# A four-layer gated transformer on one chip: order of key and value tiles, filling products, and GpSimd's share of a ternary weight

**Profile.** The page is one execution under the profiler, slowest core; times in us unless marked ns, Lnnn a source line. Parts: engine busy times, 40 slices in busy tenths (PEclk is TensorE's granted clock), DMA queues, the critical chain, the costliest instruction groups (busy, mean ns, idle before and its releaser), DMA issues. The chain is left out here.

```text
span 480.4 us, 7286 instructions; the slowest of 8 cores (469.3 to 480.4 us)
## 1 busy us (share of the span) xinstructions
PE 369.9 (77%) x2385; PEld 265.9 (55%) x2385; DVE 308.0 (64%) x1199; ACT 226.2 (47%) x498; POOL 62.2 (13%) x51
## 2 busy tenths in 40 slices
PE   0385482599676997899888899999889787577963
PEld 0021240388526896784556899742556665554843
DVE  4688885389883779997375697593264465905053
ACT  1478893388533864923451442141455343121432
POOL 2046309595000000000000000000000004000000
PEclk9999657599975999999999999995989887867698
DMA  8990060140196958459000559990000000000000
GB/s 197 276 294 19 2 224 0 54 122 1 40 310 210 332 141 319 162 199 327 2 0 1 180 218 336 319 318 30 1 1 1 2 0 3 1 0 1 0 1 9
DMA packets 6376, 55.92 MB, mean 116 GB/s; under 512 B 1106, under 2 KB 2370, under 8 KB 3266
## 3 DMA queue, kind: packets, MB, share of 16 engines
q1 hardware_dynamic: 6194, 55.41, 35.1%
q10 hardware_dynamic: 144, 0.05, 0.1%
HBM read 55.35 MB, written 0.10 MB: 115 GB/s over the span
## 5 line engine op out<-in xcount | busy, mean ns | idle before, releaser
L1262 PEld LDWEIGHTS psum<-xn_t,slots 128*128 128x128 f32 x544 | 67.8, 201 | 1.4
L1262 PE MATMUL psum<-xn_t,slots 128*128 128x100 f32 x544 | 67.8, 284 | 0.0
L1278 PE MATMUL psum<-slots,work 128*100 128x256 f32 x208 | 49.2, 381 | 4.3 <-ACT work L1322 3.8
L150 PE MATMUL psum<-ones_b,ident_b 128*128 128x128 bf16 x498 | 39.6, 248 | 11.6 <-PEq L91 11.6
L150 PEld LDWEIGHTS psum<-ones_b,ident_b 128*128 128x128 bf16 x498 | 36.1, 113 | 18.3 <-issue 17.1
L1944 DVE SCALAR_TENSOR_TENSOR work<-work 128x128 f32<-128x128 f32 x200 | 43.3, 286 | 0.1
L530 PE MATMUL psum<-work 128*128 128x361 bf16 x96 | 31.9, 463 | 12.1 <-DVE work L476 10.8
L1278 PEld LDWEIGHTS psum<-slots,work 128*100 128x100 f32 x208 | 32.8, 167 | 13.8 <-ACT work L1322 4.2
L1971 POOL TENSOR_TENSOR work<-work,rows 100x256 f32<-100x256 f32 x1 | 0.7, 725 | 286.7 <-SPq L91 286.7
L262 ACT ACT_TABLE_LOAD x20 | 25.7, 1283 | 20.8 <-PEq L91 19.5
L1637 ACT ACTIVATE work<-psum 128x100 f32<-128x100 f32 (+5 forms) x41 | 16.9, 420 | 28.6 <-PE psum L202 27.6
(11 more groups left out here) (386 smaller groups left out, 776.6 us busy)
## 6 DMA issues: line engine op xcount, KB each, us to landing
slots<-in_f_experts SPq DMA_DIRECT2D x8, 2048.0 KB, 11.9
slots<-in_f_experts SPq DMA_DIRECT2D x8, 1536.0 KB, 8.0
slots<-in_l SPq DMA_DIRECT2D x2, 2048.0 KB, 10.7
slots<-in_l SPq DMA_DIRECT2D x1, 4074.0 KB, 16.3
slots<-in_w SPq DMA_DIRECT2D x1, 3072.0 KB, 13.4
ctx_all_t<-in_l SPq DMA_DIRECT2D x1, 2624.0 KB, 11.4
ctx_all_t<-in_f SPq DMA_DIRECT2D x1, 2560.0 KB, 11.6
slots<-in_f SPq DMA_DIRECT2D x1, 2048.0 KB, 11.3
```

Of the source, the lines that this page charges most:

```text
L150: pe.matmul(c.psum[:, bank, 0:P], c.ident_b[:, :], c.ones_b[:, :], start=True, stop=True)
L1262: last = pe.matmul(c.psum[:, bank, j * S:(j + 1) * S], w[:, k, (f0 + j) * P:(f0 + j + 1) * P], c.xn_t[:, k, :], start=(k == 0), stop=(k == ...
L1278: last = pe.matmul(c.psum[0:S, downs[e % ND], 0:D], h[:, u % RING_H, j, :], w_down[:, f0 + j, :], start=(f0 + j == 0), stop=(f0 + j == FT ...
```

**Old kernel.**

| what | value |
|---|---|
| median of 3 runs | 482.77 us (482.04 to 487.94) |
| profiled execution, its own time | 482.19 us |
| its span, slowest core (core 0) | 480.4 us |
| span of the other cores | 469.3 (core 1) to 480.2 us |
| TensorE busy | 369.9 us (77%) |
| VectorE, ScalarE, GpSimd busy | 308.0, 226.2, 62.2 us |
| attention rounds of layer 0 | 92.4 to 127.6 us; GpSimd's last piece in them ends at 115.66 us |
| mean granted TensorE clock | 0.881 (core 0), 0.907 (core 1) |

**Reference program.**

```python
# layer 0: BitNet linear, used for seven weights; f1 is 1024 x 512
w_scale = max(mean(abs(W)), 1e-5)
qW = sign(W) * (abs(W) > 0.5 * w_scale)
i_scale = max(max(abs(x)), 1e-8) / 127
out = einsum(clip(round(x / i_scale), -128, 127), qW) * (w_scale * i_scale) + b

# layer 1: 8 heads of 64, keys from 361 context rows (192 wide), 64 prompt rows, 100 image rows
k = ctx @ w_k;  v = ctx @ w_v
# layer 2: 16 heads of 64, a null key and a null value ahead of 361 context rows (192 wide)
k, v = split(context @ Wkv)
k = concat([null_k, k]);  v = concat([null_v, v])
out = softmax(q k^T) v @ Wout
# layer 3: top-k attention, films and a convolution by Fourier products, feed-forward; then a BitNet feed-forward
x = x + tanh(g) * layer(layernorm(x))       # for each of the eight parts
```

**Modification.** It does four things. The key and value tiles of layers 1 and 2 all multiply the 128 rows first, and `together` names groups of tiles whose first products are all issued ahead of their second ones. The null values are no longer a product: GpSimd copies them into row 0 of the first two value tiles after ScalarE has taken these out. Blocks of filling products are cut into short ones, each behind a signal of the chain that TensorE waits for. GpSimd makes one piece of f1's signs in the key and value stage of layer 0 and seven in the rounds.

```diff
 def matmul_stage(...,
-                 then=None, turns=None):
+                 then=None, turns=None, together=()):
...
                     if need in NORMS:
-                        pe.wait_ge(normed, NORMS.index(need) + 1)
+                        n = NORMS.index(need) + 1
+                        if turns is not None:
+                            pe.wait_ge(var_ready, n)
+                            turn_over(c, pe, 8, i % BANKS)
+                            pe.wait_ge(std_ready, n)
+                            turn_over(c, pe, 10, i % BANKS)
+                        pe.wait_ge(normed, n)
...
+            group_of = {i: range(lo, hi) for lo, hi in together for i in range(lo, hi)}
+            for i, (_, products, _) in enumerate(tiles):
+                group = group_of.get(i, range(i, i + 1))
+                if i != group[0]:
+                    continue
+                for t in group:
+                    ready(t)
+                depth = len(products)
+                for n in range(depth):
+                    for t in group:
+                        last = multiply(t, tiles[t][1][n])
+                        if n == depth - 1:
+                            last.then_inc(tile_summed, 1)
...
+        def turn_beside(pe):           # in layer_norm
+            turn_over(c, pe, 10)
+            pe.wait_ge(var_ready, 1)
+            turn_over(c, pe, 8)
+            pe.wait_ge(std_ready, 1)
+            turn_over(c, pe, 10)
...
-                turn_over(c, pe, 28)
+                turn_beside(pe)
...
             turn_maxima(pe, ..., c.q_amax[:, 0:1], ...).then_inc(h_all_max, 1)   # l0_feed_forward
+            pe.wait_ge(kept, 6)
+            turn_over(c, pe, 8, 5)
+            pe.wait_ge(h_inv, 1)
+            turn_over(c, pe, 10, 5)
+            pe.wait_ge(h_shifted, 1)
+            turn_over(c, pe, 8, 5)
             pe.wait_ge(h_rounded, 1)
...
-    POOL_CUTS = (3, 5)
+    POOL_CUTS = (1, 7)
...
 def context_rows(i):
-    whole, rest = (0, slice(0, P)), (1, slice(HALF * (i % 2), HALF * (i % 2) + HALF))
-    return (rest, whole) if i % 2 else (whole, rest)
+    return (0, slice(0, P)), (1, slice(HALF * (i % 2), HALF * (i % 2) + HALF))
...
-                    turn_over(c, pe, 12, TURNED)          # attention
+                    for n in range(2):
+                        pe.wait_ge(exp_ready, n + 1)
+                        turn_over(c, pe, 8, TURNED)
+                    pe.wait_ge(inverted, 1)
+                    turn_over(c, pe, 8, TURNED)
...
+    together = [(2, len(tiles))]                           # layer1_xattn, values of the context
...
+    together.append((together[0][1], together[0][1] + OUTS))      # keys of context and prompt
...
+    together.append((len(tiles) - OUTS, len(tiles)))              # keys of the image rows
...
-                         w_kv[...], i == 0, i == 1 and n > 0)      # layer2_xattn, values
+                         w_kv[...], i == 0, i == 1)
-            if n == 0:
-                products.append(((0, 512), w, c.ident[0:1, 0:w], null_v, False, True))
...
+    together = [(1, 1 + outs // 2), (1 + outs // 2, 1 + outs), (1 + outs, 5 + outs)]
+    def null_values(pool, was_taken):
+        for g in range(2):
+            pool.wait_ge(*was_taken(1 + outs + g))
+            pool.tensor_copy(a.v[0:1, 0, g * 8:(g + 1) * 8, :], null_v).then_inc(c.nulls_set, 1)
+        pool.wait_ge(c.nulls_set, 2)
...
             for h in range(H):                            # topk_attention
                 if h % 2 == 0:
-                    turn_over(c, pe, 60, 3)
+                    for n in range(STEPS):                # STEPS = 7
+                        pe.wait_ge(linked_odd, h // 2 * STEPS + n + 1)
+                        turn_over(c, pe, 12, 3)
...
-            turn_over(c, pe, 20, 7)                       # films_and_convolution
+            turn_over(c, pe, 8, 7)
+            pe.wait_ge(linked, 4)
+            turn_over(c, pe, 6, 7)
+            for n in range(4):
+                pe.wait_ge(multiplied, n + 1)
+                turn_over(c, pe, 5, 7)
...
-    matmul_stage(c, "l3_ffn", ..., turns={0: 28, len(tiles) - 1: 6})
+    matmul_stage(c, "l3_ffn", ..., turns={0: 12, len(tiles) - 1: 6})
...
-            turn_over(c, pe, 14)                          # layer3_ffn
+            turn_over(c, pe, 4)
+            for n in range(4):
+                pe.wait_ge(linked, n + 1)
+                turn_over(c, pe, 5)
...
-            turn_over(c, pe, 40, 5)
+            pe.wait_ge(gate_act, 1)
+            turn_over(c, pe, 12, 5)
+            for n in range(6, 9):
+                pe.wait_ge(linked, n)
+                turn_over(c, pe, 10, 5)
+            pe.wait_ge(shifted, 1)
+            turn_over(c, pe, 8, 5)
```

More of the change, by code:

```diff
@@ L169, in matmul_stage, with was_taken @@
             block, (tile_summed, act_took, dve_took, linked, var_ready, std_ready, normed)):
+        def was_taken(i):
+            who = tiles[i][0]
+            return (act_took if who == "act" else dve_took), order[who].index(i) + 1
         if pool_work is not None:
@@ L172, in _ @@
             def _(pool):
[L173 to L178, removed]
+                pool_work(pool, was_taken)
         @block.tensor
@@ L183, in _, with ready @@
                 pe.wait_ge(signal, value)
-            for i, (_, products, _) in enumerate(tiles):
+            def ready(i):
                 if i >= BANKS:
@@ L191, in _, with multiply @@
                     if need in NORMS:
-                        pe.wait_ge(normed, NORMS.index(need) + 1)
+                        n = NORMS.index(need) + 1
[5 more added lines that the diff above has]
+                        pe.wait_ge(normed, n)
                     else:
                         pe.wait_ge(*was_taken(need))
+            def multiply(i, product):
                 bank = c.psum[:, i % BANKS, :]
[L196 to L203, removed]
+                (lo, hi), rows, lhs, rhs, start, stop = product
+                if rhs is None:
+                    ident = c.ident if lhs.dtype == F32 else c.ident_b
+                    dst = bank if lhs.dtype == F32 else bank.bitcast(BF16)
+                    return pe.transpose(dst[0:rows, lo:hi], lhs, ident[0:lhs.shape[0], 0:lhs.shape[0]])
+                return pe.matmul(bank[0:rows, lo:hi], lhs, rhs, start=start, stop=stop)
+            group_of = {i: range(lo, hi) for lo, hi in together for i in range(lo, hi)}
[11 more added lines that the diff above has]
+                            last.then_inc(tile_summed, 1)
         @block.scalar
@@ L1720, in layer1_xattn @@
     tiles += [keys(o, FIXED, KEYS) for o in range(OUTS)]
+    together.append((len(tiles) - OUTS, len(tiles)))
     last_values, = (values(n) for n in range(len(chunks)) if n not in fixed_chunks)
     matmul_stage(c, "l1_qkv", tiles, landed=landed, norms=[(c.x[:, 0, :], c.xn[:, 0, :])], needs=needs,
-                 spare=output_bias, func=ACT.Exp)
+                 spare=output_bias, func=ACT.Exp, together=together)
     def finish(dve, ps):
@@ L1773, in layer2_xattn @@
             products = [((0, 512), w, c.ctx_all[rows, k, lo:lo + w],
-                         w_kv[rows, k, INNER + g * 512:INNER + (g + 1) * 512], i == 0, i == 1 and n > 0)
+                         w_kv[rows, k, INNER + g * 512:INNER + (g + 1) * 512], i == 0, i == 1)
                         for i, (k, rows) in enumerate(context_rows(g))]
-            if n == 0:
-                products.append(((0, 512), w, c.ident[0:1, 0:w], null_v, False, True))
             who = "act"
@@ L1782, in layer2_xattn @@
     last_values = tiles.pop()
+    outs = INNER // P
+    together = [(1, 1 + outs // 2), (1 + outs // 2, 1 + outs), (1 + outs, 5 + outs)]
[4 more added lines that the diff above has]
+        pool.wait_ge(c.nulls_set, 2)
     def round_ffn_weights(dve, link):
@@ L1795, in layer2_xattn @@
                  norms=[(c.x[:, 0, :], rows), (rows, rows)], needs=needs, spare=round_ffn_weights,
-                 func=ACT.Exp)
+                 pool_work=null_values, func=ACT.Exp, together=together)
     def finish(dve, ps):
@@ L1961, in topk_attention @@
     RING_X = 2
+    STEPS = 1 + 2 * (R - 1)
     score_banks = (0, 1, 6, 7)
@@ L2230, in output_bias @@
         link(dve.tensor_tensor(rows, rows, c.row("L3_xattn_b2")[0:S], ALU.add))
-    matmul_stage(c, "l3_ffn", tiles, norms=[(rows, a.z)], needs=needs, func=ACT.Gelu, spare=output_bias, then=ACT.Sqrt, turns={0: 28, len(tiles) - 1: 6})
+    matmul_stage(c, "l3_ffn", tiles, norms=[(rows, a.z)], needs=needs, func=ACT.Gelu, spare=output_bias, then=ACT.Sqrt, turns={0: 12, len(tiles) - 1: 6})
     layer_norm(c, "l3_ln_out", c.xn, c.xn, into=(gate, "L3_xattn_g_norm_out", "L3_xattn_b_norm_out"))
@@ L2404, in setup @@
     c.slot_used = nc.alloc_semaphore("slot_used")
+    c.nulls_set = nc.alloc_semaphore("nulls_set")
     c.stored = nc.alloc_semaphore("out_stored")
```

**Predicted.** The largest term was TensorE's 12.68 us idleness behind GpSimd's pieces in layer 0; layer 2's key and value stage was bound by TensorE. 9.1 + 1.4 + 2.1 + 3 + 1.5 + 3 - 2 = 18 us: 482.8 to about 464.5, range 455 to 473.5.

**Effect.** New time over old: 0.9571, so faster.

| | before | after |
|---|---|---|
| median | 482.81 us (482.04 to 487.94, 4 runs) | 463.96 us (459.92 to 466.4, 4 runs) |
| ratio to before | | 0.9571, 95% interval 0.9517 to 0.9626 |
| span by core, profiled execution | 469.3 to 480.4 us | 450.4 to 461.2 us |
| median of the eight spans | 479.4 us | 453.1 us |

What follows compares the result with a forecast made beforehand.

Steps and rivals of the forecast that it cites:

- GpSimd's pieces: Layer 0's key and value stage: with one GpSimd piece there, the next stage starts about 9.1 us earlier; the rounds absorb the rest.
- Faster products behind the shorter gap: Behind layer 0's key and value stage: the shorter gap keeps TensorE faster, its eight products (2.82 us) gaining 1.4 us.
- Null products: Layer 2's key and value stage: replacing two null products by GpSimd copies off the path saves 2.1 us at full clock.
- Clock in layer 2's values: Layer 2's values: the clock falls at the one-row products; if it stays up, about 4 us, of which 3 counted.
- Grouping: Key and value tiles of layers 1 and 2: grouping products of 64 rows gives about 1.5 us over five groups.
- Fillers: Filling products behind signals: 3 us back from low clock in layers 0 and 3, 2 us lost where fillers end late.

**Why the prediction was right, and where a step of it was wrong.**

The prediction gave 464.5 us (455 to 473.5), and the kernel took 463.96. Its terms add up to 18.1 us and not to 18, which would have given 464.7. The main cause of the measured gain is two removals. One is the wait at the end of layer 0's key and value stage for two of GpSimd's three pieces; the other is the two one-row products for the null values in layer 2. With these two alone in the old kernel the time fell to 470.73 us (ratio 0.9734, interval 0.9703 to 0.9765), 12.9 of some 20.7 us. Put back alone in the changed kernel, GpSimd's three and five pieces brought the stage from 20.32 back to 29.33 us on every core, and the null products brought the values of layer 2 from 7.63 to 14.17 us or more on seven cores of eight. The fillers behind signals add 7.1 us (ratio 0.9586 with them, 0.9734 without them, with the old order of tiles in both). The order of the key and value tiles adds nothing that can be measured (0.9586 without it, 0.9571 with it).

- **GpSimd's pieces: 9.1 us forecast, 9.0 measured** in the stage (29.33 to 20.32 us), on every core. The seven pieces fit in the rounds as forecast: these take 35.5 us with five pieces and with seven. The step held because the row that ended last in the stage was read, and then the slack of the stage that took the work.
- **Faster products behind the shorter gap, 1.4 us: no gain came of them, and here the reasoning failed.** The eight products behind the wait at the end of layer 0's key and value stage took 2.82 or 2.83 us on every core before; after, 2.83 on four cores and 2.23 to 2.72 on the four others, with TensorE idle for 3.66 us ahead of them on core 0. But two instructions of VectorE, 1.29 and 2.35 us, run beside them and end 3.68 us after the first product on every core. The next stage's first product came 5.01 us after it before, and after the change 5.00 us on all cores with faster products and one other, 4.64 on the other three. VectorE ends last in that stage, which the prediction had left out, and faster products could not shorten it.
- **Null products, 2.1 us at full clock: mis-sized.** They cost 3.35 us on the core that kept its clock with them put back (10.98 against 7.63 us). Their own time was read, but not that the first of them separates two 64-row products which otherwise run side by side, about 1.05 us; the rest, 0.2, is the slower spacing of products at each further change of row count.
- **Clock in layer 2's values, 3 us: right cause, too small.** The stretch took 16.10 us on seven cores and 11.26 on the eighth before, so the clock was worth 4.8 us on those seven. With one-row products put back into the changed kernel, the clock fell in the values on seven of eight cores; with 128-row products in their place it fell there on none. The prediction had 4 us and counted 3. What it did not have is that part of this comes back: on the eighth core layer 2's attention took 41.30 us before, on the seven others 39.11 to 39.17, so 2.2 of the 4.8 us were lost again behind the values.
- **Grouping, 1.5 us: 2.45 in the stretches, none in the metric.** It gained in layer 1's stage (1.26) and layer 2's keys (0.90), but in the values only 0.29, as with the null products gone the old order overlaps its 64-row products too.
- **Fillers, 3 gained and 2 lost: mis-sized most.** They gave 7.1 us of the metric, after all losses, against 1 forecast. The films with the convolution and the first half of the feed-forward in layer 3 went from 18.08 to 14.92 and from 7.88 to 5.72 us at the median: the feed-forward's products ran at full clock on all eight cores, against one before, the first of the films' on five, against one. Of the 2 us of loss only 0.67 in layer 1's attention and 0.2 us in the stretch from the second half of layer 3's feed-forward to the last one (12.38 to 12.57) are found.
- **From sum to metric: a step that was missing.** The stretches add up to 26 us on the median core, the metric fell by 19 to 21. Before, seven of eight cores of the profiled execution ended within 1.5 us of each other; after, the clock falls at places that differ by core, and the eight end between 450.4 and 461.2 us. Layer 2's attention, whose work was little changed, takes between 37.4 and 41.3 us on different cores of the changed kernel, and 42.09 at the median with the two removals alone; layer 2's feed-forward went from 12.77 to 14.11 us. So a part of the gain was given back to half-rate clock elsewhere, and the underrated terms and this loss about cancelled. That the time came out within 0.6 us of the forecast is luck; that it fell for the two largest reasons named is not.

What stays open is why the clock falls longer in layer 2's attention on some cores than on others; no experiment isolated it. Open too is whether it is the single row or the zeros of the null product that bring the clock down in the values, and why one core of eight kept it, before the change and with the null products put back. Nor was each of the fillers tried alone, so that what each is worth is known only from its stretch.

**What to carry to other kernels.**

A helper engine's work costs what it adds behind the last other engine of its stage: find a stage with slack at its end and move the work there. A product of one row is not cheap on TensorE: here it took 1.05 us, as long as one of 128 rows in its place, it broke the overlap of two half-height products, and on seven cores of eight the clock was at half for what followed; here a copy by an idle engine was better. Where the clock is at stake, read all cores: one that differs is a free experiment, and the slowest of eight decides, so a gain of the median core can be only in part a gain of the kernel (26 us against 19 to 21 here).
